# A fused attention and feed-forward layer on one core: a semaphore increment after most waits of three engines, and the order of two score matmuls

## The chip, the cores and the metric

One Trainium2 chip, one of its cores. The metric is the device time of the whole program in microseconds (us). The kernel before takes 765.58 us (median of three runs, 764.68 to 766.48).

## What is computed

32 sequences of 256 tokens, width 128, in fp32. First causal attention with 16 heads of width 8 and a distance decay, with a residual and a layer norm; then a five-matrix feed-forward net with a residual and a layer norm:

```
scores = (Q K^T) / sqrt(8), -inf above the diagonal, minus (i - j)
x = layernorm(x + softmax(scores) V Wo^T + bo)
h = silu(x W1^T * s1) * (x W2^T * s2)           # 128 -> 512
h = gelu(h H1^T * s1'); h = gelu(h H2^T * s2')  # 512 -> 512, twice
out = layernorm(x + h W3^T * s3)                # 512 -> 128
```

## The kernel before

Two sequences make a pair (512 tokens); there are 16 pairs. Each of the five engines runs a list of named steps that was written out by hand. A fill (PE_FILL, ACT_FILL, ...) starts the pipeline with pairs 0 to 2, then 14 equal slots (PE_ORDER, ACT_ORDER, DVE_ORDER, POOL_ORDER, SP_ORDER) follow, then a drain. In a slot, attention of pair t runs beside the end of attention and the start of the feed-forward net of pair t-1 and the rest of the net of pair t-2. An engine works strictly down its list; between engines there are only counting semaphores. `Signal.wait` waits for the count that a pair and a part of it need. A `wait_ge` is an instruction of its own in the source (line 272 of the profile, inside `Signal.wait`).

The steps that matter here, b being the sequence of the pair and n one of eight groups of two heads:

- `s` (lines 634 and 637, TensorE): scores with queries on the partitions, for the row maxima. Two heads, each in its own 32 rows of the array, each one matmul of 256 columns and one of 128. `smax` (line 961, VectorE) adds the mask and takes the maxima; it frees the two PSUM banks for `s` two steps on.
- `mT`, `mTc`, `mTl`, `mTd`: the maxima are transposed (TensorE), split in a high and a low part (VectorE) and sent into spare rows of `qs` by SyncE (line 552).
- `st` (lines 674 and 676, TensorE): scores again, keys on the partitions, with the maxima subtracted by those rows. Per head, a matmul of 256 columns into columns 128 to 383 of the bank and one of 128 columns into columns 0 to 127. `exp` (line 809, ScalarE) reads both heads' banks; `sel` (line 1105, GpSimd) zeroes what lies above the diagonal; `pv` (line 693, TensorE) multiplies by V. A slot has 16 `st` steps, which PE_ORDER puts in nine places: seven places of two steps and two of one.
- `araw` copies the result to `raw`; SyncE gathers the softmax sums (`gather`, 558) and the numerators (`repack`, 564), VectorE inverts the sums (`arec`, 1001), SyncE spreads them in four transfers (`spread`, 571), GpSimd multiplies (`amul`, 1129), TensorE applies Wo (`wo`, 702).
- `res1`, `lnstat` (1017, 1021), `rstd` (1111 to 1122, GpSimd), `lnnorm`: the layer norms. `x1lo` (1031, VectorE) frees the bank for the next pair's `qq` (608).
- `g`, `u`, `h`, `w3h`, `w3l` (589, 595, 751, 759): the feed-forward matmuls, in high and low parts; `hlo` (1148, 1154, GpSimd) makes the low parts.

All transfers are issued by SyncE, in the order of SP_ORDER: the pair before's `gather`, `repack` and `spread` for b = 0, the same for b = 1, `xload`, `tload`, four `mTd`, `kstack`, `qstack`, `store`.

Of the kernel before, what the change touches and what calls it, by code (L numbers as in the profile page):

```python
# [251 lines left out]
def build_layer(nc, x, xtok, wq, wk, wv, wo, vecs, bv, bo, w1, w2, h1, h2, w3, qrows, krows, out):  # L252
    ctx = ExitStack()
    with ctx:  # L254
# [236 lines left out]
        assert len(pieces) == len(spare)  # L491
        parts_of = (slice(0, FIRST_PIECES), slice(FIRST_PIECES, len(pieces)))
        block = ctx.enter_context(nc.Block())


        @block.sync
        def _(sp):
# [12 lines left out]
            def run(steps):  # L510
                for s, q in steps:
# [6 lines left out]
                    elif kind == "xload":  # L518
                        q_full.wait(sp, q - 2)
                        x_loaded.wait(sp, q - 1)  # L520
                        load_x(q)
                    elif kind == "tload":
                        zT_ready[0].wait(sp, q - 1)
                        sp.dma_start(x_tok[:], xtok[q]).then_inc(xtok_loaded.sem, 16)
                    elif kind in ("qstack", "kstack"):
# [3 lines left out]
                        if q == 0:  # L529
                            sp.wait_ge(rows_done, ROWS_DONE)  # L530
                        t_full.wait(sp, q - 2)
                        if q == 1:
                            sp.wait_ge(rows1_done, 2 * U)
                        qklo_ready.wait(sp, q, w + 1)
                        if q:
                            part_cols, part_done = slice(0, TOK), stacked.sem
                        else:
                            part_cols, part_done = slice(s[1] * T, s[1] * T + T), half_stacked[s[1]]
# [7 lines left out]
                    elif kind == "mTd":  # L546
                        _, b, lo = s
                        (mT_lo_ready if lo else mT_hi_ready).wait(sp, q, b + 1)
                        for it in range(2):
                            cols = slice(b * T + it * P, b * T + it * P + P)  # L550
                            src = (mT_lo if lo else mT_hi)[C * U * it:C * U * (it + 1), :]
                            sp.dma_start(qs[p][MAX_FIRST + lo * MAX_STEP::32, :, cols].bitcast(F32),
                                         src.bitcast(F32)).then_inc(m_sent.sem, 16)
                    elif kind == "gather":
                        _, b, half = s
                        raw_ready.wait(sp, q, b + 1)
                        spread[b].wait(sp, q - 1)
                        sp.dma_start(sums[b][64 * half:64 * half + 64, :],
                                     raw[1::8, half * T:(half + 1) * T]).then_inc(gathered[b].sem, 16)
                    elif kind == "repack":  # L560
                        _, b, half = s
                        raw_ready.wait(sp, q, b + 1)
                        attT_ready.wait(sp, q - 1, b + 1)
                        sp.dma_start(num[64 * half:64 * half + 64, b * T:(b + 1) * T],
                                     raw[0::2, half * T:(half + 1) * T]).then_inc(repacked[b].sem, 16)
                    elif kind == "spread":
                        _, b, row = s
                        if row == 0:
                            attT_ready.wait(sp, q - 1, b + 1)
                            rec_ready.wait(sp, q, b + 1)  # L570
                        sp.dma_start(den[row::4, b * T:(b + 1) * T], sums[b][:]).then_inc(spread[b].sem, 16)
                    elif kind == "store":
                        ln_part[1].wait(sp, q)
                        sp.dma_start(out[q], o_tok[:]).then_inc(stored.sem, 16)

# [6 lines left out]
        def _(pe):  # L582
            def slot_program(split_weights):
# [15 lines left out]
                def run(steps):  # L599
                    for s, q in steps:  # L600
# [62 lines left out]
                        elif kind == "st":  # L663
# [5 lines left out]
                            for e, bank in enumerate(banks):  # L669
# [3 lines left out]

                                pe.matmul(ps[:, bank, P:P + T], kr[:, 0:P], qr, start=True, stop=False,  # L674
                                          skip_group_check=True)
                                last = pe.matmul(ps[:, bank, 0:P], kr[:, P:T], qr[:, P:T], start=False,  # L676
                                                 stop=True, skip_group_check=True)
# [226 lines left out]
        def _(dve):  # L904
# [16 lines left out]
            def run(steps):  # L921
                for s, q in steps:
# [30 lines left out]
                    elif kind == "smax":  # L953
# [3 lines left out]
                        if n == 0:  # L957
                            mT_full.wait(dve, q - 1, b + 1)
                        for e, bank in enumerate(SCORE[n % 2]):
                            for it, cols, mask in ((1, slice(0, T), causal[:]), (0, slice(T, T + P), causal[:, P:T])):  # L960
                                part = nc.vector.tensor_tensor_reduce(  # L961
                                    ps[:, bank, cols], ps[:, bank, cols], mask, 1.0, LOWEST,
                                    ALU.add, ALU.max, m32[b][:, max_col(c + e, u, it)])
                        part.then_inc(s_free.sem, 1)
                    elif kind == "smax1":
# [3 lines left out]
                        if (n, e) == (0, 0):  # L969
                            mT_full.wait(dve, q - 1, b + 1)  # L970
                        for it, cols, mask in ((1, slice(0, T), causal[:]), (0, slice(T, T + P), causal[:, P:T])):
                            part = nc.vector.tensor_tensor_reduce(
# [35 lines left out]
                    elif kind == "lnstat":  # L1008
# [9 lines left out]
                        for j in range(TT):  # L1018
                            if j == 0:
                                ln_stats[n].wait(dve, q)  # L1020
                            nc.vector.bn_aggr(mv[n][:, j, :], st6[n][:, j, :]).then_inc(ln_mv[n].sem, 1)
                    elif s == ("lnnorm", 2):
# [60 lines left out]
        def _(pool):  # L1083
# [13 lines left out]
            def run(steps):  # L1097
                for s, q in steps:
                    kind, p = s[0], q % 2
                    if kind == "sel":  # L1100
                        _, b, n = s
                        u, c = n // 2, 2 * (n % 2)
                        t_free.wait(pool, q, HP * b + n + 1)
                        diag = pt[u][:, c:c + 2, 0:2 * P]
                        nc.gpsimd.affine_select(out=diag, in_=diag, compare_op=ALU.is_ge, fill=0.0, base=0,  # L1105
                                                pattern=[[0, 2], [0, 2], [1, P]],
                                                channel_multiplier=-1).then_inc(masked.sem, 1)
                    elif kind == "rstd":
                        n = s[1] - 1
                        ln_mv[n].wait(pool, q)  # L1110
                        nc.gpsimd.tensor_scalar(ve[n][:], mv[n][:, :, 1], EPS, None, ALU.add
                                                ).then_inc(ln_ve[n].sem, 1)
# [6 lines left out]
                        if n == 0:  # L1119
                            ln_neg.wait(pool, q)  # L1120
                            ln_rstd[0].wait(pool, q)
                            nc.gpsimd.tensor_tensor(shift[:], neg_mean[:], rstd[0][:], ALU.mult
                                                    ).then_inc(ln_shift.sem, 1)
                    elif kind == "amul":
                        b = s[1]
                        l_full.wait(pool, q - 1, 1)
                        repacked[b].wait(pool, q)
                        spread[b].wait(pool, q)
                        nc.gpsimd.tensor_tensor(attT[:, b * T:(b + 1) * T], num[:, b * T:(b + 1) * T],
                                                den[:, b * T:(b + 1) * T], ALU.mult).then_inc(attT_ready.sem, 1)  # L1130
                    elif kind == "xbo":
                        if q == 0:
                            pool.wait_ge(bo_in, 16)
                        xtok_loaded.wait(pool, q)
                        nc.gpsimd.tensor_tensor(x_tok[:], x_tok[:], bo_sb[:].unsqueeze(1).broadcast_to([P, TT, D]),
# [82 lines left out]
```

## Time and profile before

| | |
|---|---|
| time, median of three | 765.58 us |
| the profiled execution | 765.58 us, span of its instructions 763.8 us |
| TensorE matmul busy | 718.2 us, 94% |
| VectorE, ScalarE, GpSimd busy | 589.2, 551.9, 509.5 us |
| mean granted TensorE clock | 0.985 |
| instructions in the trace | 18191 |

Busy time is the union of an engine's instructions; a matmul's end is modelled, so that a short gap between matmuls doesn't show as idle. Waits and semaphore increments are not counted as busy and have no row of their own. In a timeline, "idle before" is time in which the engine had nothing running, with what released it.

### The profile page before, as it was taken

Reading aid. Unit: us, or ns where it says so; the run is one execution under the profiler, and the core shown is the slowest. Engines: PE = TensorE matmul, PEld = TensorE weight load, DVE = VectorE, ACT = ScalarE, POOL = GpSimd, SP = SyncE. Lnnn points to the kernel's source line nnn. Section 1 sums busy time; section 2 is a strip of 40 time slices with the busy share of each in tenths; the row PEclk is TensorE's granted clock in tenths of the full one; section 3 lists DMA queues with packets and bytes.
Section 4 is the critical chain, followed back from the end, with each engine's and each line's share of the span. In section 5 each row is a group of like instructions: output and inputs, shape, how many; then the busy total and the mean of one; then the engine's idle time right before and its main releaser. Section 6 shows DMA issues by size and latency. Waiting matters only on the chain. (4 is left out here: it accounts for less than half of the span.)

```text
span 763.8 us, 18191 instructions
## 1 busy us (share of the span) xinstructions
PE 718.2 (94%) x5993; PEld 494.1 (65%) x5993; DVE 589.2 (77%) x2761; ACT 551.9 (72%) x876; POOL 509.5 (67%) x616
## 2 busy tenths in 40 slices
PE   4698999999999999999999999999999999999995
PEld 2475566666767666676766666676666667676663
DVE  3988588797878779797878879787878879787142
ACT  5265558768595977869596876869597786959683
POOL 4155565858577585857668585857768585767864
PEclk9997899999999999999999999999999999999998
DMA  7511310313131130313122040312113030310100
GB/s 211 202 34 33 111 43 12 133 30 120 46 111 51 46 105 17 128 37 114 49 74 80 14 134 29 120 46 111 52 57 93 17 131 21 118 33 22 27 1 29
DMA packets 56487, 54.31 MB, mean 71 GB/s; under 512 B 28072, under 2 KB 36584, under 8 KB 56392
## 3 DMA queue, kind: packets, MB, share of 16 engines
q1 hardware_dynamic: 56392, 53.12, 21.5%
q8 instruction: 50, 0.82, 0.4%
q14 instruction: 45, 0.37, 0.2%
HBM read 12.20 MB, written 4.19 MB: 21 GB/s over the span
## 5 line engine op out<-in xcount | busy, mean ns | idle before, releaser
L961 DVE CUSTOM_DVE_ANT_0 ps<-ps,causal 128x256 f32<-128x256 f32 (+1 forms) x928 | 297.2, 391 | 24.2 <-PE ps L637 24.1
L1148 POOL TENSOR_TENSOR hlo<-hf,hhi 128x512 fp32r<-128x512 f32 x128 | 163.9, 1286 | 93.2 <-ACT hhi L893 91.7
L1105 POOL TENSOR_SCALAR_AFFINE_SELECT pt<-pt 128x512 f32<-128x512 f32 x256 | 160.6, 636 | 97.3 <-ACT pt L809 91.9
L809 ACT ACTIVATE pt<-ps 128x768 f32<-128x768 f32 x256 | 194.7, 811 | 25.5 <-PE ps L676 23.0
L883 ACT ACTIVATE hf<-ps,vec_sb 128x512 f32<-128x512 f32 x128 | 86.2, 684 | 100.0 <-PE ps L595 100.0
L589 PE MATMUL ps<-hhi,h_hi 128*128 128x512 f32 x496 | 146.0, 415 | 0.3 <-ACT hhi L893 0.3
L595 PE MATMUL ps<-hlo,h_hi 128*128 128x512 f32 x496 | 139.1, 398 | 1.1 <-POOL hlo L1154 0.7
L961 DVE DVE_READ_ACCUMULATOR2_ANT m<- 128x1 f32 x928 | 129.8, 140 | 0.0
L595 PEld LDWEIGHTS ps<-hlo,h_hi 128*128 128x128 f32 x496 | 93.4, 188 | 28.2 <-POOL hlo L1154 5.9
L693 PE MATMUL ps<-pt,vst 128*32 128x256 f32 (+1 forms) x2048 | 105.7, 335 | 0.1
L589 PEld LDWEIGHTS ps<-hhi,h_hi 128*128 128x128 f32 x496 | 85.3, 188 | 20.5 <-ACT hhi L893 0.7
L893 ACT CAST hhi<-hf 128x512 fp32r<-128x512 f32 x128 | 77.9, 621 | 3.5
L693 PEld LDWEIGHTS ps<-pt,vst 128*32 128x32 f32 x2048 | 55.9, 110 | 36.9 <-issue 8.3
L674 PE MATMUL ps<-qs,ks 32*128 32x256 f32 x512 | 76.0, 391 | 3.5 <-DMA qs<-mT_lo 1.0
L1154 POOL TENSOR_TENSOR hlo<-hf,hhi 128x512 fp32r<-128x512 f32 x60 | 75.6, 1280 | 0.7 <-ACT hhi L832 0.6
L634 PE MATMUL ps<-ks,qs 32*128 32x256 f32 x464 | 65.0, 387 | 8.4 <-DVE m L961 8.3
L634 PEld LDWEIGHTS ps<-ks,qs 32*128 32x128 f32 x464 | 32.6, 185 | 55.4 <-DVE m L961 31.5
L674 PEld LDWEIGHTS ps<-qs,ks 32*128 32x128 f32 x512 | 40.8, 187 | 39.6 <-issue 16.2
L589 PE MATMUL ps<-x1hi,w_hi 128*128 128x512 f32 x128 | 62.3, 487 | 1.7 <-DVE lo_flag L1078 1.0
L1049 DVE SCALAR_TENSOR_TENSOR hf<-ps,half_s,sg 128x512 f32<-128x512 f32 x60 | 44.4, 741 | 8.2 <-PE ps L595 4.7
L595 PE MATMUL ps<-x1lo,w_hi 128*128 128x512 f32 x128 | 50.4, 394 | 0.0
L1036 DVE SCALAR_TENSOR_TENSOR sg<-sg,ps 128x512 f32<-128x512 f32 x64 | 43.6, 682 | 8.5 <-ACT sg L859 5.4
(117 smaller groups left out, 1102.7 us busy)
## 6 DMA issues: line engine op xcount, KB each, us to landing
ks<-k_hi SPq DMA_DIRECT2D x30, 256.0 KB
qs<-q_hi SPq DMA_DIRECT2D x30, 256.0 KB
xT<-in_x SPq DMA_DIRECT2D x16, 256.0 KB, 2.8
x_tok<-in_xtok SPq DMA_DIRECT2D x16, 256.0 KB, 2.8
num<-raw SPq DMA_DIRECT2D x64, 64.0 KB, 2.0
den<-sums SPq DMA_DIRECT2D x128, 32.0 KB, 1.9
out<-o_tok SPq DMA_DIRECT2D x16, 256.0 KB, 2.5
ks<-k_lo SPq DMA_DIRECT2D x15, 256.0 KB
```

Of the source, the lines that this page charges most:

```text
L589: pe.matmul(acc, w_hi[name][:, col[k]:col[k] + P], hi(k), start=(k == 0), stop=False)
L595: last = pe.matmul(acc, w_hi[name][:, col[k]:col[k] + P], lo(k), start=False, stop=(k == n - 1))
L634: pe.matmul(ps[:, bank, 0:T], qr[:, P:T], kr, start=True, stop=False, skip_group_check=True)
L674: pe.matmul(ps[:, bank, P:P + T], kr[:, 0:P], qr, start=True, stop=False, skip_group_check=True)
L693: last = pe.matmul(acc, vst[p][:, 2 * b + kb, u, c, :], pr, start=(kb == 0 and not odd), stop=(kb == 1 and odd == 1), skip_group_check=True)
L809: nc.scalar.activation(pt[u][:, c:c + 2, :], ps[:, first:last + 1, 0:3 * P], ACT.Exp).then_inc(t_free.sem, 1)
L883: nc.scalar.activation(hf[:, n % 4, :], ps[:, FB[m % 2], :], ACT.Gelu, scale=vec_sb[:, col:col + 1]).then_inc(f_gelu.sem, 1)
L893: nc.scalar.copy(h_hi[layer % 2][:, m, :], hf[:, n % 4, :]).then_inc(hhi_ready.sem, 1)
L961: part = nc.vector.tensor_tensor_reduce(ps[:, bank, cols], ps[:, bank, cols], mask, 1.0, LOWEST, ALU.add, ALU.max, m32[b][:, max_col(c + e ...
L1105: nc.gpsimd.affine_select(out=diag, in_=diag, compare_op=ALU.is_ge, fill=0.0, base=0, pattern=[[0, 2], [0, 2], [1, P]], channel_multiplier ...
L1148: nc.gpsimd.tensor_tensor(h_lo[layer % 2][:, m, :], hf[:, n % 4, :], h_hi[layer % 2][:, m, :].bitcast(F32), ALU.subtract).then_inc(hlo_rea ...
L1154: nc.gpsimd.tensor_tensor(lo[:, m, :], gated(q, m), hi[:, m, :].bitcast(F32), ALU.subtract).then_inc(h0lo_ready.sem, 1)
```

## The change

The change adds a semaphore `steps_passed` for each of SyncE, VectorE and GpSimd and a helper `carry` that increments it by one on the engine. `carry` is called after waits: on SyncE between the wait and the transfer in every kind of step with a wait; on VectorE in `smax`, `smax1` and between the two halves of `lnstat`; on GpSimd in `sel`, `rstd`, `amul` and `xbo`. Nothing waits for these semaphores. Two more edits: all four rows of `spread` now wait for the reciprocals and for the previous multiply, where only row 0 did; and in `st` the matmul of 128 columns is issued ahead of that of 256 columns, for each of the two heads.

```diff
+        steps_passed = {n: sem("passed_" + n) for n in ("sp", "dve", "pool")}
+
+        def carry(eng, name):
+            eng.sem_inc(steps_passed[name], 1)
...
                         t_full.wait(sp, q - 2)
+                        carry(sp, "sp")
                         if q == 1:
                             sp.wait_ge(rows1_done, 2 * U)
+                            carry(sp, "sp")
                         qklo_ready.wait(sp, q, w + 1)
+                        carry(sp, "sp")
...
                         (mT_lo_ready if lo else mT_hi_ready).wait(sp, q, b + 1)
+                        carry(sp, "sp")
...
                         raw_ready.wait(sp, q, b + 1)
                         spread[b].wait(sp, q - 1)
+                        carry(sp, "sp")
                         sp.dma_start(sums[b][64 * half:64 * half + 64, :],
...
                         _, b, row = s
-                        if row == 0:
-                            attT_ready.wait(sp, q - 1, b + 1)
-                            rec_ready.wait(sp, q, b + 1)
+                        rec_ready.wait(sp, q, b + 1)
+                        attT_ready.wait(sp, q - 1, b + 1)
+                        carry(sp, "sp")
                         sp.dma_start(den[row::4, b * T:(b + 1) * T], sums[b][:]).then_inc(spread[b].sem, 16)
...
-                                pe.matmul(ps[:, bank, P:P + T], kr[:, 0:P], qr, start=True, stop=False,
+                                pe.matmul(ps[:, bank, 0:P], kr[:, P:T], qr[:, P:T], start=True, stop=False,
                                           skip_group_check=True)
-                                last = pe.matmul(ps[:, bank, 0:P], kr[:, P:T], qr[:, P:T], start=False,
+                                last = pe.matmul(ps[:, bank, P:P + T], kr[:, 0:P], qr, start=False,
                                                  stop=True, skip_group_check=True)
...
                         wait_max(s_full, dve, q, HP * b + n + 1)
                         if n == 0:
                             mT_full.wait(dve, q - 1, b + 1)
+                        carry(dve, "dve")
...
                             if j == 0:
                                 ln_stats[n].wait(dve, q)
+                                carry(dve, "dve")
...
                         t_free.wait(pool, q, HP * b + n + 1)
+                        carry(pool, "pool")
...
                         ln_mv[n].wait(pool, q)
+                        carry(pool, "pool")
...
                             ln_neg.wait(pool, q)
+                            carry(pool, "pool")
                             ln_rstd[0].wait(pool, q)
...
                         l_full.wait(pool, q - 1, 1)
+                        carry(pool, "pool")
```

## Rows read from the trace of the kernel before

**Rows 1.** The page: span of the profiled execution.

```profile
span 763.8 us, 18191 instructions
```

**Rows 2.** Busy time by window: length, then PE, PEld, DVE, ACT, POOL busy.

```profile
0.00:40.00 40.00, 23.38 (x85) 14.33 (x85) 27.62 (x153) 14.77 (x28) 11.06 (x18) 1.00 0.62 198
416.00:460.00 44.00, 43.44 (x380) 29.92 (x379) 36.60 (x175) 33.74 (x54) 31.28 (x38) 1.00 0.23 72
```

**Rows 3.** Who waited for whom: total us, times, longest.

```profile
DVE sums L1001 <- DMA sums<-raw: 35.1, 29, 4.1
PEld ps L674 <- ACT pt L809: 11.8, 31, 1.0
```

**Rows 4.** Loads (PEld) and matmuls (PE) of one st step, then a pair.

```profile
401.25 0.19 PEld L674 LDWEIGHTS ps<-qs,ks 32*128 32x128 f32 x2
401.35 0.19 PEld L676 LDWEIGHTS ps<-qs,ks 32*128 32x128 f32 x2
401.47 0.23 PE L676 MATMUL ps<-qs,ks 32*128 32x128 f32 x2
401.62 0.16 PEld L693 LDWEIGHTS ps<-pt,vst 128*32 128x32 f32 x8
...
399.77 0.40 PE L674 MATMUL ps<-qs,ks 32*128 32x256 f32 x4
```

**Rows 5.** ScalarE timeline: begin and end of the exp stretch.

```profile
386.54 0.69 ACT L800 ACTIVATE q_hi<-ps,bq_scaled 128x512 fp32r<-128x512 f32 x1 [0.23 <-PE ps L608]
...
400.26 2.29 ACT L809 ACTIVATE pt<-ps 128x768 f32<-128x768 f32 x3 [0.34 <-PE ps L676]
```

**Rows 6.** SyncE's queue: transfers issued, start and length of the merged issues.

```profile
404.48 3.28 SPq L571 DMA_DIRECT2D den<-sums  x4
410.93 2.50 SPq L571 DMA_DIRECT2D den<-sums  x4
401.39 0.59 SPq L558 DMA_DIRECT2D sums<-raw  x1
402.09 0.56 SPq L558 DMA_DIRECT2D sums<-raw  x1
410.93 0.56 SPq L571 DMA_DIRECT2D den<-sums  x1
411.54 0.59 SPq L571 DMA_DIRECT2D den<-sums  x1
```

**Rows 7.** One slot: waits behind SyncE on VectorE, TensorE, GpSimd, loads.

```profile
410.30 0.55 DVE L1001 RECIPROCAL sums<-sums 128x64 f32<-128x64 f32 x1 [1.20 <-DMA sums<-raw]
406.63 0.39 PE L634 MATMUL ps<-ks,qs 32*128 32x256 f32 x2 [0.28 <-DVE m L961]
414.85 0.74 POOL L1129 TENSOR_TENSOR attT<-num,den 128x256 f32<-128x256 f32 x1 [0.25 <-DMA den<-sums]
416.47 0.52 PEld L702 LDWEIGHTS ps<-wo_sb,attT 128*128 128x128 f32 x4
```

**Rows 8.** End of smax n=4 and the load behind it, two slots.

```profile
195.13 0.14 DVE L961 DVE_READ_ACCUMULATOR2_ANT m<- 128x1 f32 x1
195.32 0.18 PEld L634 LDWEIGHTS ps<-ks,qs 32*128 32x128 f32 x2 [0.20 <-DVE m L961]
586.23 0.14 DVE L961 DVE_READ_ACCUMULATOR2_ANT m<- 128x1 f32 x1
587.46 0.20 PEld L634 LDWEIGHTS ps<-ks,qs 32*128 32x128 f32 x4 [0.36 <-issue]
```

**Rows 9.** VectorE's x1lo, and the load of qq that waits for it.

```profile
427.96 0.68 DVE L1031 TENSOR_TENSOR x1lo<-ps,x1hi 128x512 fp32r<-128x512 f32 x1
428.70 0.30 PEld L608 LDWEIGHTS ps<-xT,wq_sb 128*128 128x128 f32 x2 [0.25 <-DVE x1lo L1031]
```

**Rows 10.** GpSimd in `rstd`: a step behind a separate wait.

```profile
421.58 1.04 POOL L1117 TENSOR_TENSOR rstd<-ve,neg_half 128x4 f32<-128x4 f32 x1
422.76 0.20 POOL L1122 TENSOR_TENSOR shift<-neg_mean,rstd 128x4 f32<-128x4 f32 x1
```

More of the change, by code:

```diff
@@ L548, in run @@
                         (mT_lo_ready if lo else mT_hi_ready).wait(sp, q, b + 1)
+                        carry(sp, "sp")
                         for it in range(2):
@@ L557, in run @@
                         spread[b].wait(sp, q - 1)
+                        carry(sp, "sp")
                         sp.dma_start(sums[b][64 * half:64 * half + 64, :],
@@ L563, in run @@
                         attT_ready.wait(sp, q - 1, b + 1)
+                        carry(sp, "sp")
                         sp.dma_start(num[64 * half:64 * half + 64, b * T:(b + 1) * T],
@@ L567, in run @@
                         _, b, row = s
-                        if row == 0:
-                            attT_ready.wait(sp, q - 1, b + 1)
-                            rec_ready.wait(sp, q, b + 1)
+                        rec_ready.wait(sp, q, b + 1)
+                        attT_ready.wait(sp, q - 1, b + 1)
+                        carry(sp, "sp")
                         sp.dma_start(den[row::4, b * T:(b + 1) * T], sums[b][:]).then_inc(spread[b].sem, 16)
@@ L573, in run @@
                         ln_part[1].wait(sp, q)
+                        carry(sp, "sp")
                         sp.dma_start(out[q], o_tok[:]).then_inc(stored.sem, 16)
@@ L1020, in run @@
                                 ln_stats[n].wait(dve, q)
+                                carry(dve, "dve")
                             nc.vector.bn_aggr(mv[n][:, j, :], st6[n][:, j, :]).then_inc(ln_mv[n].sem, 1)
@@ L1133, in run @@
                             pool.wait_ge(bo_in, 16)
+                            carry(pool, "pool")
                         xtok_loaded.wait(pool, q)
```

## The prediction

> **What bounds the kernel now.** I began with the page: the span is 763.8 us [rows 1] and the run took 765.58, so 1.8 us lie around the span; the median of the three runs is the same 765.58. Then the busy times by window. In a steady slot TensorE is busy 43.44 us of 44, VectorE 36.60, ScalarE 33.74, GpSimd 31.28; in the first 40 us TensorE has only 23.38 [rows 2]. The reader is to see that TensorE's list is the bound for 14 slots, with about 0.5 us of open time in each. A steady slot lasts some 43.4 us, so an added tenth of a microsecond in each of 14 slots is 1.4 us in all. TensorE is also where the other engines' lateness comes out: so I next asked the list of waits who is late where. VectorE stood 29 times, 35.1 us in all, for the gather transfers, and TensorE's loads of `st` stood 31 times, 11.8 us, for the exps [rows 3]. The kernel is therefore a set of nearly tied chains: TensorE's own list, ScalarE in the exps, and SyncE's transfers with VectorE behind them.
>
> **The order in `st`.** In one step the two heads' first loads start at 401.25, the second ones (same rows of the array) at 401.35, the second matmuls at 401.47, and the next work's load at 401.62: a step takes 0.38 us up to there [rows 4]. I read it thus: a load takes about 0.11 us, the matmul of 256 columns then streams for about 0.11 (0.22 from the load to the next matmul), and the second load lies wholly under it. The 128 columns stream for half of that, 0.05, and 0.10 remain until the array takes the next, different shape. With 128 columns first the second load (0.11) outlasts the matmul above it (0.05), and the long stream comes last with nothing under it: 0.11 + 0.11 + 0.11 + 0.10 = 0.43, 0.05 more. Four heads issued together start at one moment, with the 256-column rows 0.40 long as for two [rows 4], so a pair of steps pays once. A slot has nine such places, and the fill's list has 32 steps in 27 places: 14 x 9 + 27 = 153 places, 7.7 us if all of it were on the path, and nothing if none. Much of it is not. From the q_hi at 386.54 to the wait of 0.34 at 400.26 ScalarE is never idle [rows 5]: there the exps set the pace, TensorE waits for banks, and what it loses it gets back at the next wait. Behind 400.26 it is TensorE that is late, and four places lie between there and the end of the list. So I take 4 x 0.05 = 0.20 per slot, 2.8 us, and for the fill, with open time of its own, half of 27 x 0.05: 0.7. Sum 3.5; ends 0 and 7.7.
>
> On this the Trainium skill has a rule ("TensorE: Matmul & The Clock Gate", section "The mechanism"): a weight load overlaps a running matmul only when it goes to another group of rows. By it both orders would be a plain sum of the same loads and streams, and this term would be nothing. The trace doesn't agree: the second loads, of the same rows, start 0.12 before the first matmul has made way for the second one.
>
> **The increments on SyncE.** The increment takes over the wait that stood with the transfer, so each step gains one instruction that SyncE works through by itself. Its price is in the trace: two transfers with no wait between them stand 0.05 apart (410.93 + 0.56 to 411.54), two with one separate wait between them 0.10 (401.39 + 0.59 to 402.09) [rows 6]. So 0.048 each, which I take; below it there is nothing that an instruction more could be, above it a dearer write of the semaphore: I allow twice as much. Per slot: `mTd` 4, the stacks 2, `store` 1, `xload` and `tload` 2, `gather` 4, `repack` 4, and `spread` 1 for the first row and 2 for each of the others (they had no wait at all), 7 per sequence, 14: 31 instructions, 1.5 us of a queue that is idle for long stretches. What counts is the unbroken run of transfers behind the last maxima. Up to the second gather of b = 0 it holds 7 of them (2 `mTd`, 2 stacks, 1 store, 2 gathers): 0.33 late. Then `spread` 7, 0.33, and two gathers 0.10: `arec` of b = 1 is 0.76 late. The repacks are absorbed by SyncE's own wait for the reciprocals. Then `spread` again, 0.33: `amul` of b = 1 is 1.09 late.
>
> Against this stands what is open. TensorE stood 0.28 at `s` n = 2, which comes through `arec` of b = 0 [rows 7]; TensorE itself is 0.20 late by then, so the excess is 0.13, and in some five of the slots where this wait is set by the gathers it counts: 0.7 us. `arec` of b = 1 waited 1.20 for its gather [rows 7], so all of its lateness goes on to `smax` n = 3 and 4, whose end releases an `s`. The margin there, end of the maxima to the load, is 195.32 - 195.27 = 0.05 in one slot and 587.46 - 586.37 = 1.09 in another [rows 8]. Read so, four slots have 0.04, six between 0.24 and 0.56, four 0.77 to 1.10. An excess of about 0.45 over TensorE's own lateness costs 4 x 0.42 in the first, about 0.8 in all in the middle ones, nothing in the last: 2.4 us. `amul`: attT ended at 415.59, `wo` began at 416.47, 0.88 of margin [rows 7], against an excess of 1.09 less what TensorE has lost by then, 0.4 to 0.8: nothing. Sum 3.1; ends 0 and, if all of 1.09 less 0.2 came through in every slot, 12.5.
>
> **The increments on VectorE and GpSimd.** They cost where the engine stands waiting, because what follows is handed on only after the semaphore has come. GpSimd shows what such a detour takes: 422.76 - 422.62 = 0.14 with a separate wait for the instruction before it [rows 10]. Part of that is there without a wait too, so I take 0.08 per waited step, ends 0 and 0.14. Where VectorE is working, its queue covers the increment. Behind it are queued the other maxima and `x1lo`; that ended at 428.64 and `qq` loaded at 428.70, 0.25 after the load engine went idle [rows 9]: a tie, so the 0.08 comes through, in 13 slots: 1.0 us. `sel` waits often but `pv` has other work ahead of it; in `rstd` one increment comes after `ln_mv` (+0.08) and the other takes a wait off `shift` (-0.08). Nothing for both; if a margin is gone, 0.08 per slot. Ends of the part: 0 and 14 x 0.3 = 4.2.
>
> The Trainium skill ("PSUM — Partial Sum Buffer", section "Engine vs sequencer instructions") says that such an increment waits only until the earlier instructions are dispatched, not until they are complete. If it drained the engine instead, every `smax` would pay its own tail, 0.14 [rows 8] x 16 x 14 = 31 us; no row of before shows an increment by itself.
>
> **Fill and drain.** In the fill 48 `smax1` and the transfers of maxima pass through the same hand-overs; I take 1.5 (ends 0 and 4). In the drain fewer steps of TensorE lie ahead of `wo`, so SyncE's 1.09 comes through in good part, and the last norm's chain has two hand-overs: 1.3 (ends 0 and 2).
>
> **Sum.** 3.5 + 3.1 + 1.0 + 1.5 + 1.3 = 10.4 us. Span 774.2, time 776.0.
>
> **Rivals.** (a) SyncE's chain is the whole story: the increment costs up to twice 0.048, the margins of [rows 8] are used up and `wo` waits too. Then each slot loses about 1.2: 14 x 1.2 = 16.8, with fill and drain 3: 785.4. For it: 29 waits for the gathers [rows 3]; against it: only the first slots have no margin. (b) TensorE bears the full price of the new order, 7.7, as it is 98.7% busy, with 1.0 + 3.1 + 2.8 beside: 780.2. Against it: the 31 waits for exps. (c) Everything is hidden: the increments lie under work and TensorE gets all of its 0.05 back at waits: 765.6 to 767. Against it: rows 9, a tie in every slot. (d) Faster: SyncE's issues now and then are long. Four spreads took 3.28 in one sequence and 2.50 in the next [rows 6]; the 0.78 comes from a single slow issue. Some five slots have such an issue on the path. If the added instructions move these issues to another moment, off the path, at most 5 x 0.6 = 3 us come back: 762.6 with everything else at nothing. It decides only if the other terms stay below 3 us.
>
> By the rule of the skill on loads the sum would be 10.4 - 3.5 = 6.9, 772.5; I give it a tenth, within the forecast's own range.
>
> **Chances.** Forecast 776, itself from 770 to 781: 0.60, of which the tenth. (a) 0.13. (b) 0.12. (c) 0.09. (d) 0.06. The range 768 to 785 leaves out (d), (c) and the dear half of (a). This kernel's measurement tells 0.2%, 1.5 us, from no change. Faster 0.06, within it 0.09, slower 0.85.
>
> **What would show it.** In the changed kernel an `st` step alone should take 0.43 from its first load to the next work's load, with the second matmul 0.22 behind the first; if it still takes 0.38, the term is wrong. Transfers should stand 0.10 to 0.15 apart, spreads 0.15. `arec` of b = 1 should wait 1.5 or more, and `s` loads should show new waits for `smax` n = 4 in the early slots. `qq` should come 0.08 later behind `x1lo`. If `wo` waits for attT in most slots, it is (a); if TensorE's idle time is as before and only its busy time has grown by 7, it is (b).

## The result

The changed kernel takes 778.26 us (median of four runs, 777.25 to 780.0), the kernel before 766.03 beside it (four runs, 764.68 to 767.14): ratio 1.0167, 95% interval 1.015 to 1.0184, so 12.8 us more, 11.5 to 14.1. Forecast were 776.0 in a range of 768 to 785.

The profiled execution took 777.21 us. First its page: span, then busy time by engine (share of the span, instructions).

```profile
span 775.5 us, 19036 instructions
PE 728.8 (94%) x5993; PEld 496.0 (64%) x5993; DVE 590.6 (76%) x2761; ACT 554.2 (71%) x876; POOL 509.5 (66%) x616
```

Against [rows 1] the span is 11.7 longer and the trace has 845 instructions more. The counts of the engines' own work are the same. What was added is semaphore instructions, which count as busy nowhere. Busy time by window: length, then PE, PEld, DVE, ACT, POOL busy, granted clock, DMA share, GB/s.

```profile
0.00:40.00 40.00, 22.24 (x83) 13.38 (x83) 27.01 (x150) 14.77 (x28) 11.06 (x18) 0.66 0.62 198
424.00:468.75 44.75, 44.19 (x381) 30.23 (x380) 36.71 (x175) 33.51 (x53) 31.41 (x38) 1.00 0.22 71
111.00:691.00 580.00, 571.31 (x4895) 390.79 (x4893) 473.31 (x2244) 437.67 (x692) 402.00 (x484) 1.00 0.22 70
```

The same stretch of slots in the kernel before, a row not shown yet:

```profile
111.00:680.00 569.00, 559.80 (x4881) 387.00 (x4882) 469.96 (x2226) 434.61 (x691) 400.66 (x483) 1.00 0.22 71
```

The two windows start at one moment, when the changed kernel is some 2 us behind, and end at about the same point of the work. TensorE had nothing running for 9.2 us of it before (569.00 - 559.80) and for 8.7 after, so the loss doesn't show as idle time of TensorE. The cleanest measure of how late the kernel is, slot by slot, is the first weight load of `wo`. In the changed kernel:

```profile
73.79 0.29 PEld L719 LDWEIGHTS ps<-wo_sb,attT 128*128 128x128 f32 x1 [0.23 <-issue]
422.63 0.19 PEld L719 LDWEIGHTS ps<-wo_sb,attT 128*128 128x128 f32 x1
687.51 0.19 PEld L719 LDWEIGHTS ps<-wo_sb,attT 128*128 128x128 f32 x1
```

and in the kernel before, beside the 416.47 of [rows 7]:

```profile
71.49 0.29 PEld L702 LDWEIGHTS ps<-wo_sb,attT 128*128 128x128 f32 x1 [1.65 <-issue]
676.94 0.19 PEld L702 LDWEIGHTS ps<-wo_sb,attT 128*128 128x128 f32 x1
```

So it is 2.3 us late at the first pair, 6.2 at the ninth, 10.6 at the fifteenth: 2.3 in the fill, then 0.6 a slot (8.3 over 14), and about 1 in the drain. How far the early part scatters from one execution to the next stands at the head of the next section. Of the waits (total us, times, longest) these answer to [rows 3] and to the text below:

```profile
DVE sums L1020 <- DMA sums<-raw: 38.9, 30, 4.1
DVE ps L979 <- PE ps L654: 26.1, 30, 6.7
PEld ps L651 <- DVE m L979: 26.1, 59, 1.8
PEld ps L691 <- ACT pt L826: 11.3, 30, 1.1
```

VectorE's wait for the gathers grew by 3.8 only, and TensorE's load of `st` waits for ScalarE as before. No single wait has taken the 12 us. Each chain is a little later, and so each still finds the others at about the same distance.

### The profile page after: what moved, and what is told of

The parts are those of the page before. It is cut to its first block, busy times and chain, and to the rows that moved or that the text cites. A ratio compares the mean times of both kernels' runs of the same rounds, so it can differ in the third digit from the quotient of the medians.

```text
span 775.5 us, 19036 instructions
## 1 busy us (share of the span) xinstructions
PE 728.8 (94%) x5993; PEld 496.0 (64%) x5993; DVE 590.6 (76%) x2761; ACT 554.2 (71%) x876; POOL 509.5 (66%) x616
## 4 chain that ended last, share of the span: by engine, by line
PE 56%; DVE 12%; ACT 9%; POOL 8%; issue 7%; SPq 4%; DMA 3%; POOLq 0%; DVEq 0%; ACTq 0%
PE ps L606 15%; PE ps L612 13%; DVE ps L979 5%; ACT pt L826 5%; POOL hlo L1179 5%; PE ps L625 4%; PE ps L651 4%; PE ps L710 4%; PE ps L691 4%; PE ps L693 3%; PE ps L719 2%; ACT sg L876 2%; POOL pt L1126 2%; PE ps L632 2%; PE ps L776 2%
## 5 line engine op out<-in xcount | busy, mean ns | idle before, releaser
L979 DVE CUSTOM_DVE_ANT_0 ps<-ps,causal 128x256 f32<-128x256 f32 (+1 forms) x928 | 297.7, 396 | 26.4 <-PE ps L654 26.1
L826 ACT ACTIVATE pt<-ps 128x768 f32<-128x768 f32 x256 | 195.0, 809 | 31.8 <-PE ps L693 28.8
L979 DVE DVE_READ_ACCUMULATOR2_ANT m<- 128x1 f32 x928 | 134.4, 145 | 0.0
L651 PE MATMUL ps<-ks,qs 32*128 32x256 f32 x464 | 67.3, 387 | 8.3 <-DVE m L979 8.2
L651 PEld LDWEIGHTS ps<-ks,qs 32*128 32x128 f32 x464 | 34.8, 185 | 55.3 <-DVE m L979 26.1
L691 PE MATMUL ps<-qs,ks 32*128 32x128 f32 x512 | 65.5, 330 | 2.7 <-ACT pt L826 0.9
L693 PE MATMUL ps<-qs,ks 32*128 32x256 f32 x512 | 67.0, 340 | 0.0
```

What stands on the lines that cost most here:

```text
L651: pe.matmul(ps[:, bank, 0:T], qr[:, P:T], kr, start=True, stop=False, skip_group_check=True)
L691: pe.matmul(ps[:, bank, 0:P], kr[:, P:T], qr[:, P:T], start=True, stop=False, skip_group_check=True)
L693: last = pe.matmul(ps[:, bank, P:P + T], kr[:, 0:P], qr, start=False, stop=True, skip_group_check=True)
L826: nc.scalar.activation(pt[u][:, c:c + 2, :], ps[:, first:last + 1, 0:3 * P], ACT.Exp).then_inc(t_free.sem, 1)
L979: part = nc.vector.tensor_tensor_reduce(ps[:, bank, cols], ps[:, bank, cols], mask, 1.0, LOWEST, ALU.add, ALU.max, m32[b][:, max_col(c + e ...
```

## The experiments

Lateness below is the start of `wo` against the kernel before in the two profiled executions. It scatters from one execution to the next, most of all early. The kernel with the later store (last group below) has the fill of the kernel before, and still its first `wo` is 1.5 us late:

```profile
72.94 0.50 PEld L703 LDWEIGHTS ps<-wo_sb,attT 128*128 128x128 f32 x2 [1.34 <-issue]
```

It is 2.4 late at the second and third pair and 0.9 at the fifteenth, and the kernel as a whole is not slower. So lateness up to about 2.4 at the first pairs and about 1 at the fifteenth is not put down to an edit, nor are the 2.3 of the changed kernel's fill. Times are in us; gains and losses are the ratio's, with its 95% interval.

**The four parts, one alone in each kernel.** First the order of the two matmuls of `st`:

```diff
-    pe.matmul(ps[:, bank, P:P + T], kr[:, 0:P], qr, start=True, ...)
-    last = pe.matmul(ps[:, bank, 0:P], kr[:, P:T], qr[:, P:T], start=False, ...)
+    pe.matmul(ps[:, bank, 0:P], kr[:, P:T], qr[:, P:T], start=True, ...)
+    last = pe.matmul(ps[:, bank, P:P + T], kr[:, 0:P], qr, start=False, ...)
```

> The order of the two st matmuls alone, no increments. Theory A (nearly tied chains; TensorE gets part of its 0.05 back at waits for exps): a single st step takes 0.43 instead of 0.38 from load to the next work's load, the time rises by 2 to 4.5 us, to 768 to 770.5. Rival B (TensorE's list bears it all, 153 places of 0.048): +7.3 us. Rival C (the increments alone make the loss): within 1 us of before.

Then SyncE's increments with the waits of all four `spread` rows:

```diff
                         rec_ready.wait(sp, q, b + 1)
                         attT_ready.wait(sp, q - 1, b + 1)
+                        carry(sp, "sp")
                         sp.dma_start(den[row::4, ...
```

> Increments on SyncE alone, with the two waits ahead of all four spread rows; VectorE, GpSimd and the st order as before. Theory A: arec of b = 1 is late by some 0.75 and the s behind smax n = 4 waits in the slots with little margin: +3 to 5 us. Without TensorE's own lateness to hide behind, somewhat more than its share in the sum. Rival B: within 2 us of before. Rival C: +8 us or more.

VectorE's (`smax`, `smax1`, `lnstat`):

```diff
                         wait_max(s_full, dve, q, HP * b + n + 1)
+                        carry(dve, "dve")
```

> Increments on VectorE alone. The trace of the changed kernel shows 0.15 from the handled wait to the first mask-and-max where VectorE stood waiting. Theory A: that comes through at x1lo and qq and in the fill's smax1: +1.5 to 4 us. Rival B: within 1 us of before. A variant of C (this hand-over is the largest part): +5 us or more.

GpSimd's (`sel`, `rstd`, `amul`, `xbo`):

```diff
                         t_free.wait(pool, q, HP * b + n + 1)
+                        carry(pool, "pool")
```

> Increments on GpSimd alone. Theory A and rival B: sel has other work of TensorE ahead of it, rstd gains as much as it loses: within 1 us of before. A variant of C (each sel hands its 0.1 on to pv, and the norm's chain is late): +3 us or more.

| part alone | median | loss, interval | late at the first `wo`, at the fifteenth |
|---|---|---|---|
| order in `st` | 770.22 | 4.5 (3.4 to 5.5) | 1.0, 5.0 |
| SyncE | 768.99 | 3.5 (2.2 to 4.9) | 1.5, 2.1 |
| VectorE | 770.28 | 4.1 (3.1 to 5.1) | 2.1, 4.6 |
| GpSimd | 767.31 | 1.3 (0.5 to 2.0) | 0.4, 1.0 |

The order and SyncE came out as theory A had them. VectorE's 4.1 is at the upper end of what was expected (1.5 to 4), and GpSimd's 1.3 a little above (within 1).

They sum to 13.4 against 12.8 for the whole. The losses add, which one chain alone with the others in its shadow would not do. Rival B, that TensorE bears the order in full (7.3 to 7.7), falls with 4.5. The changed kernel's own `st` step, its loads:

```profile
407.21 0.19 PEld L691 LDWEIGHTS ps<-qs,ks 32*128 32x128 f32 x2
407.32 0.19 PEld L693 LDWEIGHTS ps<-qs,ks 32*128 32x128 f32 x2
407.64 0.59 PEld L710 LDWEIGHTS ps<-pt,vst 128*32 128x32 f32 x16
```

and its matmuls:

```profile
407.21 0.33 PE L691 MATMUL ps<-qs,ks 32*128 32x128 f32 x2
407.38 0.33 PE L693 MATMUL ps<-qs,ks 32*128 32x256 f32 x2
407.64 0.86 PE L710 MATMUL ps<-pt,vst 128*32 128x256 f32 x16
```

From the first load to the next work's load it is 0.43 (407.64 - 407.21), where [rows 4] give 0.37. With 128 columns first the second matmul begins 0.17 behind the first instead of 0.22, and the next work 0.26 behind that instead of 0.15. So the second matmul is 0.06 earlier and the next work 0.11 later behind it; why the next work waits longer behind the 256 columns, no row tells. The whole is the same in every one of the 27 steps that stand alone in the slots: 0.425 to 0.429 us, with the order alone as well, against 0.373 to 0.386 in the kernel before. Alone, the order makes each slot about 0.29 later (4.0 over 14, of which about 1 us can be scatter).

**Is it the instruction or the held wait?** On VectorE the same increments were issued behind the work that the wait guards; the wait is then part of the first mask-and-max again.

```diff
                         wait_max(s_full, dve, q, HP * b + n + 1)
-                        carry(dve, "dve")
                         for e, bank in enumerate(SCORE[n % 2]):
                             ...
                         part.then_inc(s_free.sem, 1)
+                        carry(dve, "dve")
```

> Same count of VectorE increments as e3_vector, but each stands behind the work that the wait guards, so the wait is fused again with the first mask-and-max, the first aggregation and so on. Theory A (the 4.1 us of e3_vector is the held hand-over: 0.148 us from release to the first mask-and-max where before showed 0.024): back to 766 to 767 us, at most 1 us above before for the instructions themselves. Rival B (what costs is the number of instructions in VectorE's queue): as e3_vector, 769.5 to 770.5. The hand-over from the release of a mask-and-max to its start should read 0.02 to 0.03 us again under A.

Measured 765.88, loss -0.1 (-0.9 to 0.8): the whole 4.1 is gone with every instruction still there. One hand-over, from TensorE's matmul to VectorE's mask-and-max, in four kernels. TensorE's row comes first, then VectorE's row, in each. With the increment between (VectorE's part alone):

```profile
329.70 0.24 PE L644 MATMUL ps<-ks,qs 32*128 32x128 f32 x4
```

```profile
330.12 0.43 DVE L969 CUSTOM_DVE_ANT_0 ps<-ps,causal 128x256 f32<-128x256 f32 x1 [0.84 <-PE ps L644]
```

With the increment behind:

```profile
326.79 0.23 PE L644 MATMUL ps<-ks,qs 32*128 32x128 f32 x4
```

```profile
327.05 0.43 DVE L968 CUSTOM_DVE_ANT_0 ps<-ps,causal 128x256 f32<-128x256 f32 x1 [0.95 <-PE ps L644]
```

In the kernel before, the same slot:

```profile
326.60 0.23 PE L637 MATMUL ps<-ks,qs 32*128 32x128 f32 x4
```

```profile
326.86 0.43 DVE L961 CUSTOM_DVE_ANT_0 ps<-ps,causal 128x256 f32<-128x256 f32 x1 [0.73 <-PE ps L637]
```

And in the changed kernel:

```profile
420.04 0.23 PE L654 MATMUL ps<-ks,qs 32*128 32x128 f32 x4
```

```profile
420.45 0.43 DVE L979 CUSTOM_DVE_ANT_0 ps<-ps,causal 128x256 f32<-128x256 f32 x1 [1.08 <-PE ps L654]
```

From start to start: 0.42 and 0.41 with the increment between, 0.26 and 0.26 without. Over all such waits of VectorE the first mask-and-max starts 0.175 us behind its release with the increment between (median of 47 waits, and of 46 in the changed kernel), 0.024 in the kernel before and 0.023 with the increment behind (40 each). A held hand-over costs 0.15 us on VectorE.

SyncE had the same edit (increments behind each step's transfers, the waits on every `spread` row kept):

> Same edit as e2_sync (all of SyncE's increments and the spread waits on every row), but each increment is issued behind the step's transfers instead of between its wait and its transfer. Theory A (what cost the 3.5 us of e2_sync is that each increment stands in SyncE's in-order queue, about 0.048 us an instruction, wherever it stands): 768.5 to 769.5 us, no different from e2_sync. Theory B (what costs is that an increment holds the wait in front of the transfer, so the transfer is no longer issued in the instruction that waits): back to 766 to 767 us, of which the spread waits on rows 1 to 3 may keep up to 0.5. A value near 767.7 would say that half and half holds: the first transfer of each step is earlier, later ones are not.

Measured 769.4, loss 3.3 (2.2 to 4.4): as with the increments in front. So holding the hand-over is at least not the whole cost on SyncE. But the edit was not as clean as the expectation has it. Behind the transfer an increment is an instruction of its own, while in front of it waits and increment are one instruction in the trace. The traces count 18434 instructions with the increments in front and 18722 behind, 243 and 531 more than before [rows 1]. So the edit took the held hand-over away and put 288 instructions in its place: the two can offset each other, and the run doesn't tell the one from the other. What the two kernels share, the waits on `spread` rows 1 to 3 among it, was not tried apart.

**Where in the program?** VectorE's increments in the fill alone:

```diff
+            filling[0] = True
             run(fill_steps(DVE_FILL))
+            filling[0] = False
```

> VectorE's increments only in the steps before the first slot's steady run and nowhere else (the rest of the kernel as before). In e3_vector the first attention-output product was already 2.05 us late, and 4.87 at the last. Theory A (a delay in the fill is carried to the end unchanged, since no slot has slack to take it back): +2.0, 767.8 to 768.6 us. Rival B (the fill's delay is regained in the slots, as VectorE's waits there have slack): within 0.5 of before, 766 to 766.8. Rival C (the fill carries all of it and the slots nothing): 770.

Measured 766.21, loss 0.5 (-0.3 to 1.2). Theory A, a delay in the fill is carried to the end (767.8 to 768.6), falls by the time. `wo` was 1.9 late at the first pair and 1.1 at the fifteenth, no more than in the kernel with the later store, so it doesn't show how much the increments cost in the fill and whether it was got back. VectorE's 4.1 therefore comes mostly from behind the fill, 3.6 by the difference (give or take 1.3), about a quarter of a microsecond in each slot.

**Do the losses add?** The whole change without the new order in `st`:

> The whole change except the order of the two score matmuls: all increments on SyncE, VectorE and GpSimd and the spread waits, with the score tiles issued as before. Theory A (the costs of the parts add up, as 4.5 for the order, 3.5, 4.1 and 1.3 for the three engines against 12.2 for the whole change): 8 to 9 us over before, 774 to 775. Rival B (the increments of different engines hide one another, and the order pays on top of the longest): 770.5 to 772. Rival C (the order is hidden once the increments are there, so that this comes out as the whole change): 777.5 to 778.5.

Measured 775.23, loss 9.2 (8.0 to 10.3), against 8.9 for the three parts. The order then adds 3.6 on top, against 4.5 alone. Additive within the intervals. The waits of three kernels show how they meet. Order alone:

```profile
DVE sums L1001 <- DMA sums<-raw: 31.0, 29, 4.0
```

SyncE's part alone:

```profile
DVE sums L1018 <- DMA sums<-raw: 41.7, 29, 3.9
```

All increments, no new order:

```profile
DVE sums L1020 <- DMA sums<-raw: 46.3, 30, 4.1
```

Before, VectorE waited 35.1 for the gathers [rows 3]. The new order takes 4.1 off it, SyncE's part adds 6.6, all increments add 11.2, and with the order 38.9 remain. A wait that shrinks here means only that another chain has become later.

**The other way round: can one of the chains be shortened?** All four edits are on the kernel before. First SyncE's redundant waits left out:

```diff
-                        raw_ready.wait(sp, q, b + 1)
-                        spread[b].wait(sp, q - 1)
+                        if half == 0:
+                            raw_ready.wait(sp, q, b + 1)
+                            spread[b].wait(sp, q - 1)
```

> The kernel before with SyncE waits left out that an earlier wait on the same queue already covers: both of the second gather half, raw_ready of both repack halves, attT_ready of the second repack half and of spread row 0, and t_full of the later of the two stack steps; 12 to 13 waits a slot fewer, nothing else changed. By the trace of before a second wait puts 0.048 us between two transfers (0.098 us against 0.050). Theory A (SyncE's queue is one of several nearly tied chains, so that an instruction more costs and one less gives nothing or little, as TensorE and VectorE then set the end): 765.2 to 766.2 us. Theory B (the queue sets the pace in every slot, at 0.2 to 0.3 us a slot for the 0.2 us gained ahead of the reciprocals): 762 to 763.5. Theory C (no instruction count on SyncE matters, and the 3.5 us of e2_sync came from the spread waits on rows 1 to 3 being held): also no change, but then e5 and e2 agree by chance.

The trace has 133 instructions fewer. Measured 765.33, -0.7 (-1.5 to 0.1): nothing that can be told from no change. It speaks against theory B, and leaves A and C both standing.

Then VectorE's last gate product ahead of the first reciprocal:

```diff
-    ("gate", 3, -2), ("arec", 0, -1), ("gmul", 3, -2), ("smax", 0, 0, 0), ...
+    ("gate", 3, -2), ("gmul", 3, -2), ("arec", 0, -1), ("smax", 0, 0, 0), ...
```

> The kernel before with one step of VectorE's slot moved: the last gate product of the pair two back (gmul, 0.75 us) goes ahead of the first reciprocal of the sums (arec), which waits 1.1 us for its gather (30 such waits, 35.1 us in the whole kernel, half of them this step). Theory A (the chain of VectorE's mask-and-max steps is one that sets the slots, as 0.148 us against 0.024 at each release cost 4.1 us in e3_vector): up to 0.7 us a slot off the path of VectorE, of which TensorE, nearly tied, gives back only its own waits: 761 to 764.5 us. Theory B (TensorE's busy time is the bound, 94% of the span, and VectorE's waits are slack): 765 to 766.2. Rival C (the reciprocal is the later step, so that spread and the attention-output product come later): 767 to 772.

Measured 771.11, loss 5.4 (4.3 to 6.6), where theory A had a gain; it is rival C that came. VectorE in the kernel before:

```profile
443.36 0.69 DVE L997 COPY raw<-ps 128x512 f32<-128x512 f32 x1
446.98 0.55 DVE L1001 RECIPROCAL sums<-sums 128x64 f32<-128x64 f32 x1 [0.82 <-DMA sums<-raw]
448.00 0.75 DVE L1049 SCALAR_TENSOR_TENSOR hf<-ps,half_s,sg 128x512 f32<-128x512 f32 x1 [0.47 <-PE ps L595]
448.67 0.42 DVE L961 CUSTOM_DVE_ANT_0 ps<-ps,causal 128x256 f32<-128x256 f32 x1
```

and with the two swapped:

```profile
447.04 0.69 DVE L997 COPY raw<-ps 128x512 f32<-128x512 f32 x1
451.66 0.75 DVE L1049 SCALAR_TENSOR_TENSOR hf<-ps,half_s,sg 128x512 f32<-128x512 f32 x1 [1.83 <-PE ps L595]
452.33 0.54 DVE L1001 RECIPROCAL sums<-sums 128x64 f32<-128x64 f32 x1
452.79 0.41 DVE L961 CUSTOM_DVE_ANT_0 ps<-ps,causal 128x256 f32<-128x256 f32 x1
```

The product itself waits for TensorE, and in both kernels it starts 4.6 behind the copy (448.00 - 443.36, 451.66 - 447.04). The reciprocal had run in that wait for nothing. Behind it, it comes 1.7 later (3.62 to 5.29 behind the copy), and the first mask-and-max 0.44 later (5.31 to 5.75). 14 x 0.44 = 6.2 would be the price if only the mask-and-max counted; the later reciprocal may have a share, which the run doesn't tell apart. The mistake was to read the 0.82 of wait as free time without asking what the next step waits for: the [0.47 <-PE ps L595] on the row below says it.

Third the store:

```diff
-    ("gather", 0, 0, -1), ..., ("repack", 0, 1, -1), ("spread", 0, 0, -1), ..., ("qstack", 1), ("store", -2),
+    ("gather", 0, 0, -1), ..., ("repack", 0, 1, -1), ("store", -3), ("spread", 0, 0, -1), ..., ("qstack", 1),
```

> The kernel before with the store of a pair moved on SyncE from ahead of the next slot's first gather to behind its two first repacks (0.49 us of queue, where SyncE then waits 0.56 us for the reciprocals anyway). Theory A (the gathers are released by VectorE's copy about 0.25 us before the queue reaches them, and the reciprocal waits for them): 0.2 to 0.25 us a slot, of which half reaches TensorE: 763 to 765 us. Theory B (slack there): 765.3 to 766.3. Rival C (the store's issue runs long, over 1 us, in the new place and delays the spreads): 766.5 to 769.

Measured 764.85, -1.2 (-2.1 to -0.4): the one kernel that beats the one before, by 0.16%, as theory A had it. SyncE in that slot:

```profile
444.45 0.66 SPq L545 DMA_DIRECT2D qs<-no_max  x1
445.36 1.25 SPq L559 DMA_DIRECT2D sums<-raw  x2
446.70 1.18 SPq L565 DMA_DIRECT2D num<-raw  x2
447.94 0.58 SPq L575 DMA_DIRECT2D out<-o_tok  x1
449.11 3.33 SPq L572 DMA_DIRECT2D den<-sums  x4
```

The store (447.94 to 448.52) lies wholly in SyncE's wait for the reciprocals, which ends at 449.11. The gathers now follow the last stack transfer (445.11) after 0.25.

The three together:

> The edits of e9_drop_waits, e10_gmul_first and e11_store_later together, to see whether what they give adds up and whether the kernel before can be beaten. Theory A (VectorE's chain and SyncE's queue are tied, so that only both together give something): 758 to 763 us, more than the sum of the three. Theory B (TensorE's own list is the bound): 764.5 to 766. The sum of the three by their own forecasts is 761 to 764.

Measured 770.35, loss 4.4 (3.3 to 5.5), against 3.5 for the sum of the three measured (-0.7 + 5.4 - 1.2). Both theories, 758 to 763 and 764.5 to 766, missed: the dear one decides.

## Why the prediction was right, and where it wasn't

The direction and the size came out: 10.4 more forecast, 12.8 measured, inside the forecast's own 770 to 781. It held because the sum was made of several small terms on tied chains, and the runs show that these add. That it came so near is partly luck: VectorE's term was about four times too small, SyncE's was worked out from about twice the instructions that the trace shows, and the 2.8 for fill and drain, which belong to the parts and not beside them, made up for some of what was missing. By its steps:

- **Order in `st`: 3.5 forecast, 4.5 measured (3.4 to 5.5).** The 0.05 per place was right: 0.43 a step against 0.37. The way to it was not. By the forecast the second load outlasts the matmul above it and holds the second matmul at 0.22; that matmul begins at 0.17, and the time sits in what follows it. That the two differences come to the forecast's 0.05 is luck. The count may have been low: alone, a slot loses 0.29, nearer six places than four, but with the scatter it can be anything from four to seven. The Trainium skill's rule ("TensorE: Matmul & The Clock Gate", "The mechanism") would have made this term nothing; the measurement, 4.5, decides against it here.
- **SyncE: 3.1 forecast, 3.5 measured (2.2 to 4.9), but its working isn't borne out.** I had it in the slots, at `s` n = 2 and behind the maxima of the early ones. In the profiled execution, at 767.67 one of the two shortest of its kernel, the lateness was 1.5 in the fill, rose to 2.9 by the fifth pair and then stayed between 2.1 and 2.7; with the increments behind it rose from 2.1 to 4.7 by the ninth pair. Both lost it early, but the early scatter is as large, so the place isn't shown. The named marks missed. With the whole change the reciprocal waits 1.14, not 1.5 or more, for its gather:

```profile
416.30 0.55 DVE L1020 RECIPROCAL sums<-sums 128x64 f32<-128x64 f32 x1 [1.14 <-DMA sums<-raw]
```

  and TensorE's loads of `s` wait less for the maxima, 26.1 against this row of before (with SyncE's part alone it is 31.8, as before):

```profile
PEld ps L634 <- DVE m L961: 31.5, 76, 1.6
```

  The number of instructions was wrong, since two waits and the increment share one: SyncE's part adds 243 in all, about 15 a pair, where I had 31 a slot. Two `spread`s stand 0.12 apart (410.62 + 0.56 to 411.30), not 0.15:

```profile
410.62 0.56 SPq L587 DMA_DIRECT2D den<-sums  x1
411.30 0.56 SPq L587 DMA_DIRECT2D den<-sums  x1
```

  and two gathers, which had a separate wait before, hardly took longer, 1.27 with SyncE's part alone against 1.26 (401.39 to 402.09 + 0.56) in [rows 6]:

```profile
404.02 1.27 SPq L573 DMA_DIRECT2D sums<-raw  x2
```

- **VectorE: 1.0 forecast, 4.1 measured (3.1 to 5.1). This is the term that was mis-sized.** I priced a held hand-over at 0.08 and counted one a slot, `x1lo` to `qq`. It is 0.15; the 0.14 of [rows 10] was near it, and no row stood behind taking about half. It is paid where VectorE stands idle for TensorE at `smax`, 30 times by the list of waits above. At the named place nothing shows: in the changed kernel `qq` loads 0.05 behind the end of `x1lo` (435.04 - 434.99), where [rows 9] have 0.06, with the same wait of 0.25:

```profile
434.30 0.69 DVE L1051 TENSOR_TENSOR x1lo<-ps,x1hi 128x512 fp32r<-128x512 f32 x1
```

```profile
435.04 0.30 PEld L625 LDWEIGHTS ps<-xT,wq_sb 128*128 128x128 f32 x2 [0.25 <-DVE x1lo L1051]
```

  Without the fill's share, which I had put in another term, 3.6 was measured where 1.0 was forecast. This excess, 2.6, is as large as the 2.4 by which the whole came out above the forecast. That the whole cost hangs on the hand-over is shown by the increments issued behind, -0.1. The other bound was rightly left out. The Trainium skill ("PSUM — Partial Sum Buffer", "Engine vs sequencer instructions") has such an increment wait for dispatch and not for completion. A drain at every `smax` would have made 31 us, against 4.1 measured.
- **GpSimd: nothing forecast, 1.3 measured (0.5 to 2.0).** I had 0.08 lost behind `ln_mv` and 0.08 won at `shift`. The signs are right: with GpSimd's part alone `rstd` starts 0.20 behind the end of the aggregation by VectorE that it waits for (421.12 + 0.38 to 421.70) against 0.09 in the kernel before (420.61 + 0.38 to 421.08), and `shift` 0.07 behind `rstd` (422.20 + 1.05 to 423.32) against 0.14 in [rows 10].

```profile
421.12 0.38 DVE L1028 BATCH_NORM_AGGREGATE mv<-st 128x2 f32<-128x6 f32 x4
```

```profile
421.70 0.22 POOL L1120 TENSOR_SCALAR ve<-mv 128x4 f32<-128x4 f32 x1 [2.25 <-DVE mv L1028]
```

```profile
423.32 0.20 POOL L1132 TENSOR_TENSOR shift<-neg_mean,rstd 128x4 f32<-128x4 f32 x1
```

  That leaves 0.04 a slot, about 0.6 us in all; whether `sel` pays the rest was not tried.
- **Fill 1.5, drain 1.3.** `wo` was 2.3 late at the first pair, of which 1.5 can be scatter, and about 1 was added in the drain. But the fill is no term of its own: VectorE's share of it, put alone, cost 0.5 (-0.3 to 1.2), and the four parts make up the whole without a rest.
- **`wo` never waits for attT in the slots**, as forecast, so rival (a) is out. Rival (b) is out by 4.5 for the order alone; its mark, busy time up and idle time the same, was badly chosen. TensorE's busy time rose by 10.6, but it also rose by 7.8 with the order left as before:

```profile
PE 726.0 (94%) x5993; PEld 499.1 (65%) x5993; DVE 589.5 (76%) x2761; ACT 552.4 (71%) x876; POOL 509.6 (66%) x616
```

  That is the page of the kernel with all increments and no new order. Short gaps between matmuls count as busy, so busy time doesn't tell a longer list from later inputs.
- Nothing was hidden (c) and nothing came back (d): each part alone is slower, with its interval above nothing.

What stays open: what of SyncE's part costs its 3.5 (the instructions, the held hand-overs or the waits on `spread` rows 1 to 3), where in the program it is lost, GpSimd's 1.3 by step, and what makes an `st` step longer behind its last matmul.

## What to carry to other kernels

Where several engines reach their meeting points within some tenths of a microsecond of each other, price an edit on each of them by its own row and add; don't let one hide another, and don't expect a shortened chain to give much back alone. Keep an instruction that does nothing for the data out of the place between a wait and the work it guards: behind the work it was free on VectorE, in front of it 4.1 us. (On SyncE moving it gave nothing back.) Before moving a step into another's wait, read the wait on the row that follows.

## What the runs showed of the hardware

- A semaphore increment between a wait and VectorE's instruction makes the instruction start 0.15 us later (0.41 and 0.42 against 0.26 from the matmul's start), and not at all if it is issued behind the work (0.26). On GpSimd the first step of `rstd` starts 0.11 us later in the same way (0.20 against 0.09 behind VectorE's end).
- On SyncE two waits and an increment between a wait and a transfer stand in the trace as one instruction (243 more with the increments in front of the transfers, 531 more with them behind).
- An `st` step takes 0.43 us with its 128 columns first and 0.37 to 0.38 with its 256 columns first, on the same loads.
- The granted clock in the fill moved no time that can be told. The profiled execution of before was at 1.00 throughout the first 40 us. That of the changed kernel had 0.81 and then 0.50, the lower of the two levels, with TensorE mostly idle ahead of it:

```profile
0.00:20.00 20.00, 7.63 (x22) 3.16 (x22) 7.70 (x39) 10.19 (x20) 8.96 (x17) 0.81 0.69 205
20.00:40.00 20.00, 14.61 (x61) 10.22 (x61) 19.31 (x114) 4.59 (x8) 2.10 (x2) 0.50 0.55 190
```

  I first took this for a part of the loss. Runs of the kernel before at a mean clock of 0.952 to 0.961 and at 0.983 to 0.986 overlap (764.9 to 767.9 and 764.6 to 766.1, beside the last group of kernels), and one of the changed kernel at 0.986 took 778.57, in the middle of the others. In that group the runs at the higher clock are 0.9 faster on average, in the kernel with the later store 1.5 slower; over all kernels that have runs at both, they differ by 0.1, give or take 0.4. So at most about half a microsecond of the 12.8 can hang on it. In the second window TensorE did as much work (61 loads in both, busy 14.61 against 14.41 before) at half the clock: there it waits for the others.
